# Scan ahead of the output projection in a state-space mixer, with blocks and weight splits moved behind it

### What does this kernel compute?

```python
def mixer(x):                                  # chunked scan, 8 heads of 64, state 128
    z, xBC, dt = split(layernorm(x) @ W_in.T)
    x, B, C = split(silu(conv4(xBC)))
    y = Y_diag + Y_off + x * D                 # inside a chunk, from the state before it, skip
    yg = y * silu(z)
    return yg * rsqrt(mean(yg * yg) + eps) * norm_w @ W_out.T

def ffn(x):                                    # 8 experts, 2 per token, 2 shared ones
    comb = top2_normalized(sigmoid(x @ w_router.T))
    out = sum_e comb[:, e] * ((silu(x @ wg[e].T) * (x @ wu[e].T)) @ wd[e].T)
    return out + sum_j (silu(x @ sg[j].T) * (x @ su[j].T)) @ sd[j].T

x = x + mixer(x)
x = x + ffn(layernorm(x))
```

### What was edited?

Mixer: TensorE issues the new state and the scan ahead of the projection; VectorE makes the residual addition and its statistics behind the copy of the scan, and the second norm behind the next scores; GpSimd gates ahead of the second norm's square root. Drain: blocks 3 and 4 of the first shared pass stand in step 5, and block 0 of the second pass in step 6. Between the two shared experts, VectorE gates one block before the last additions of the first. Weight parts 23 to 26 are split one place earlier, and part 27 among the routed tiles.

```diff
-        ... ((22,), (23,), (24, 25), (26, 27)))
+        ... ((22, 23), (24, 25), (26,), ()))
...
-        EARLY = {3: (0,), 4: (1, 2), 5: (3,), 6: (4,)}
+        EARLY = {3: (0,), 4: (1, 2), 5: (3, 4)}
... GpSimd, mixer
                     if one:
                         rstd_gated(*one)
+                    if c < CH:
+                        gated(b, c)
                     if two:
                         rstd_second(*two)
-                    if c < CH:
-                        gated(b, c)
... ScalarE, routed tiles
-            routed_tile(1, 1, True, (28, 29))
+            routed_tile(1, 1, True, (27, 28, 29))
... VectorE, mixer
                     if one:
                         gated_low(*one)
-                    if two:
-                        add_mixer(*two)
-                        second_stats(*two)
                     if more and c == 3:
                         front_taps(b + 1, 2)
                     if c < CH - 1:
                         new_state(b, c)
                     if c < CH:
                         scanned(b, c)
                     if two:
-                        second_norm(*two)
+                        add_mixer(*two)
+                        second_stats(*two)
                     if three_ and c == 3:
                         second_low(*three_)
                     if nxt:
                         x_dt(*nxt)
                         scores(*nxt)
+                    if two:
+                        second_norm(*two)
                     if three_ and c != 3:
                         second_low(*three_)
... VectorE, shared passes and the first routed tile
-                    if par:
-                        dve.wait_ge(added, TILES * par)
+                    if before_it[0]:
+                        dve.wait_ge(added, TILES)
                     add_shared(*before_it)
...
-            add_shared(0, CH - 1)
-            shared_and_split(1, 0, None, SPLITS[2])
+            shared_and_split(1, 0, (0, CH - 1), SPLITS[2])
...
-            routed_tile(0, True)
+            turned(0)
+            for third in range(PARTS):
+                gated_tile(1, third)
+            part_low_of(6, 3)
+            expert_loaded(2)
+            turned_in(2)
... TensorE, mixer
-                    if two:
-                        project(*two)
                     if c < CH - 1:
                         new_state(b, c)
                     if c < CH:
                         scan(b, c)
+                    if two:
+                        project(*two)
                     if nxt and c == CH - 1:
                         segments(*nxt, 0)
...
                         for i in EARLY.get(c, ())[:1]:
                             gate_up(0, 0, i, (0,))
+                        if c == CH + 2:
+                            gate_up(0, 1, 0, (0,))
...
                         for i in EARLY.get(c, ())[1:]:
                             gate_up(0, 0, i)
+                        if c == CH + 2:
+                            gate_up(0, 1, 0, (1,))
... TensorE, shared passes
-            gate_up(0, 1, 0)
             pe.wait_ge(ygl_ready, TILES)
```

More of the change, by code:

```diff
@@ L218, in program @@
         SPLITS = (((), (), (), (0,)), ((1,), (2,), (3,), ()), ((4, 5), (6, 7), (8, 9), (10, 11)),
-                  ((12, 13), (14,), (15, 16), (17,)), ((18, 19), (), (20,), (21,)), ((22,), (23,), (24, 25), (26, 27)))
+                  ((12, 13), (14,), (15, 16), (17,)), ((18, 19), (), (20,), (21,)), ((22, 23), (24, 25), (26,), ()))
         def part(j, i):
```

### What did one profiled run look like?

One profiled execution on the slowest core, in us unless ns is written; L12 is line 12 of the kernel. 1 busy time (PEld: TensorE's weight loads), 2 busy tenths in 40 slices (PEclk: granted clock), 3 DMA queues, 4 the chain that ended last, 5 costly groups with the idle time before them and its releaser, 6 DMA issues.

```text
span 681.5 us, 12677 instructions
## 1 busy us (share of the span) xinstructions
PE 632.1 (93%) x3888; PEld 549.3 (81%) x3889; DVE 417.4 (61%) x844; ACT 329.1 (48%) x693; POOL 229.1 (34%) x243
## 2 busy tenths in 40 slices
PE   7878989998999888999899999889999999999992
PEld 6666878877877776978788888789999999999992
DVE  4867788878877854677767766654344344434440
ACT  4754673684585443323646545344343444443441
POOL 2015246235416520001773100134264353435421
PEclk9879999999999988999999999999999999999997
DMA  7020000000000002600488786522735545643321
GB/s 243 1 94 23 9 10 17 8 9 9 17 0 17 15 16 106 254 0 2 175 318 314 285 324 201 170 33 45 262 51 144 174 102 207 190 132 54 46 25 22
DMA packets 23108, 70.24 MB, mean 103 GB/s; under 512 B 4032, under 2 KB 15296, under 8 KB 21280
## 3 DMA queue, kind: packets, MB, share of 16 engines
q1 hardware_dynamic: 14560, 59.53, 23.2%
q0 software_dynamic: 8512, 10.26, 9.3%
HBM read 44.54 MB, written 25.24 MB: 102 GB/s over the span
## 4 chain that ended last, share of the span: by engine, by line
PE 58%; DVE 9%; ACT 4%; issue 2%; DMA 2%; DVEq 1%; POOLq 0%; POOL 0%; ACTq 0%
PE bank L1332 16%; PE bank L1334 16%; PE bank L1333 16%; PE bank L1691 3%; DMA whole<-experts_dram 2%; PE bank L1450 2%; DVE gate L986 1%; DVE ring L1218 1%; ACT hh L642 1%; PE bank L1665 1%; DVE hl L988 1%; PE bank L1433 1%; PE bank L1441 1%; PE bank L1490 1%; DVEq L960 1%
## 5 line engine op out<-in xcount | busy, mean ns | idle before, releaser
L517 POOL DMA_INDIRECT out_dram<-ry,slot_rows x39 | 61.8, 1585 | 110.2 <-ACT ry L790 76.8
L1332 PE MATMUL bank<-ring,xsh 128*128 x234 | 86.5, 370 | 3.0 <-DVE xsl L1277 2.7
L1334 PE MATMUL bank<-ring,xsl 128*128 x234 | 83.1, 355 | 0.0
L1333 PE MATMUL bank<-ring,xsh 128*128 x234 | 82.8, 354 | 0.0
L774 ACT ACTIVATE rg<-bank 128x256 f32<-128x256 f32 (+1 forms) x117 | 40.9, 350 | 78.6 <-PE bank L1334 76.5
L1291 DVE TENSOR_TENSOR rh<-rg,bank 128x256 f32<-128x256 f32 (+1 forms) x117 | 44.1, 377 | 54.1 <-ACT rg L774 53.8
L507 POOL DMA_INDIRECT pair<-xn_d,slot_token x39 | 38.3, 983 | 97.6 <-PE bank L1665 68.7
L1281 DVE TENSOR_TENSOR rhl<-bank,rhh 128x512 fp32r<-128x512 f32 x39 | 27.0, 691 | 62.6 <-ACT rhh L779 62.6
L1332 PE MATMUL bank<-x2h,ring 128*128 128x512 f32 (+1 forms) x160 | 64.7, 404 | 0.0
L1333 PE MATMUL bank<-x2l,ring 128*128 128x512 f32 (+1 forms) x160 | 63.7, 398 | 0.0
L1334 PE MATMUL bank<-x2h,ring 128*128 128x512 f32 (+1 forms) x160 | 63.4, 396 | 0.0
(11 more groups left out here) (253 smaller groups left out, 1701.0 us busy)
## 6 DMA issues: line engine op xcount, KB each, us to landing
whole<-experts_dram SPq DMA_DIRECT2D x8, 1920.0 KB, 9.2
split_d<-ring SPq DMA_DIRECT2D x16, 960.0 KB, 6.1
ring<-split_d SPq DMA_DIRECT2D x4, 3840.0 KB, 12.3
ahead_of<-experts_dram SPq DMA_DIRECT2D x2, 1920.0 KB, 12.4
xn_d<-xn SPq DMA_DIRECT2D x16, 128.0 KB, 1.7
out_dram<-res SPq DMA_DIRECT2D x4, 512.0 KB, 9.2
res<-u_dram SPq DMA_DIRECT2D x1, 1536.0 KB, 9.9
w_in_s<-w_in_dram SPq DMA_DIRECT2D x1, 776.0 KB, 7.0
```

Source lines behind the costliest of these rows:

```text
L517: pool.indirect_dma_start(out_d, bass.IndirectOffsetOnAxis(ap=slot_rows[:, n:n + 1], axis=0), ry[:, n % 2, :], None, bounds_check=(TILES + ...
L1332: pe.matmul(out, ah, bh, start=start, stop=False)
L1333: pe.matmul(out, ah, bl, start=False, stop=False)
L1334: return pe.matmul(out, al, bh, start=False, stop=stop)
```

### How long did it take before?

| | |
|---|---|
| times of three runs | 683.73, 690.23, 691.38 us (median 690.23) |
| the profiled execution's own time | 683.24 us, span 681.5 us, mean granted TensorE clock 0.979 |
| TensorE busy | 632.1 us (93%) |
| VectorE busy | 417.4 us (61%) |
| ScalarE busy | 329.1 us (48%) |
| TensorE busy in 140 to 175, 175 to 210, 210 to 245 us (mixer) | 31.84, 33.53, 32.31 us of 35 |
| TensorE busy in 245 to 280 us (drain) | 29.48 us of 35 |

### What happened to the run time?

The kernel now needs 4.8% more time.

The changed kernel took 717.79 us (median of four executions, 713.9 to 719.0) where the kernel before took 688.42 us: a ratio of 1.0478, with a 95% interval of 1.0417 to 1.0539. The direction was forecast; the time lies about 10 us above the range. Ratios use fast executions alone, without those more than 1.5% above the fastest, and so differ a little from the quotient of the medians.

The account below looks back on a forecast made before the run. TensorE was taken to bound the kernel, busy 32 to 34 of every 35 us of the mixer. 14 + 4 - 4 - 1 - 2 = 11 us, added to 687 us, gave 698 us, range 685 to 708 us.

Parts of the forecast that it names:

- The stall of the last chunk: Last chunk of batches 0, 1 and 2: TensorE's transpose waits for the late residual addition, about 4.7 us each, 14 us.
- The clock behind the stall: After each of the three stalls TensorE's clock drops, costing some 1 to 2 us each, 4 us more.
- In most chunks it should not [wait]: Mixer chunks other than the last of batches 0, 1 and 2: the new order seldom makes TensorE wait; small gain.
- The credits: Given back: about 4 us of waits behind the stall, perhaps 1 us of drain, about 2 us where routed tiles begin.
- The rival, that VectorE runs ahead and finishes the taps in time: Each scan 1.4 us sooner lets VectorE finish taps before TensorE needs the transpose; about 681 us; no own chance given.

### Why the direction was right and the size wrong

**What the loss is made of.** The kernel became 4.78% slower, about 33 us of 684 us, and the main cause is VectorE's residual addition, moved behind the convolution taps in the last chunk of three batches. Put back alone in the changed kernel it gave back 2.35 points, 16 us; made late alone in the kernel before it cost 2.72%, 18.6 us. The other half is smaller parts of the same new order. Going back part by part, the ratio fell from 1.0478 to 1.0387 with the projection ahead of the scan again, to 1.0169 with the addition ahead of the taps too, to 1.0118 with the last chunk's second norm ahead of the scores, and to 0.9998 with the whole mixer order of before. In points that is 0.9, 2.2, 0.5 and 1.2; of 684 us, 6, 15, 3.5 and 8 us. The shares depend on the order of the steps, and for the parts of 0.9 and 0.5 points the intervals of neighbouring runs overlap; the lengths of the chunks show them, the times do not.

**Where the sum went wrong.** The forecast was 11 us: 14 us for the late addition (14 of stall and 4 of clock, less 4 of waits hidden behind it), nothing for the rest of the new order in the mixer, and 3 us given back elsewhere. The late addition alone cost 18.6 us. All the rest, put at a gain of 3 us, cost some 14 us.

**The stall of the last chunk: right.** The forecast said that TensorE's transpose of the second norm, which shares a PSUM bank with the projection's sum, would wait for the addition behind 4.04 us of taps and a 0.68 us copy, some 4.7 us in each of three batches. The trace shows 5.38 us; with the addition late alone TensorE waited 4.66 us in the same chunk, which grew from 12.79 to 17.57 us. The Trainium skill, PSUM — Partial Sum Buffer, section "PSUM bank collisions raise a hardware error", has accesses guarded by bank and quadrant, or more simply by bank, rather than by address. This kernel guards by bank; what happens without the wait no run here shows.

**The clock behind the stall: right in kind, a little short in size.** After the 5.38 us wait the granted clock was 0.50 for 4.3 us, that is 1.2 GHz in place of 2.4, which costs about half of that, 2.15 us; 1 to 2 us were forecast. The Trainium skill, TensorE: Matmul & The Clock Gate, section "What's actually happening", names half rate and full rate as the only two states. The granted clock of 0.50 in that stretch agrees, with matmuls of 0.63 us in place of 0.39 us.

**"In most chunks it should not [wait]": wrong, and the largest step that failed.** The forecast put the chunks other than the last at nothing; in the changed kernel they grew by 7.60 us a batch, more than the last chunk's 5.27 us (only 0.71 us of it, in chunk 0, came with the late addition alone). It was argued from one dependency, the addition, and even that one made TensorE wait 0.69 us in chunk 0. Two others were left out. The new state waits for the product with the old state, which VectorE makes behind the work left from the chunk before; before the change, the projection's twelve matmuls stood in front of that wait. With the projection behind, the wait in chunk 1 grew from 1.07 to 1.98 us and was followed by 7.5 us at a mean granted clock of 0.57 (about 7.5 x 0.43 = 3.2 us lost), and chunk 1 went from 15.89 to 20.21 us. With the projection put back alone it took 16.00 us. And the last chunk's second norm, moved behind the scores, met a square root that GpSimd now makes after its gate, once the addition was early again: chunk 0 took 14.51 us with addition and projection both put back, and 11.62 us once that norm and its square root stood in their old places too. The last 1.2 points lie in VectorE's and GpSimd's new order in the other chunks and the drain; which operation there costs them stays open.

**The credits: two wrong, one in part right.** The sum took off 4 us of waits hidden behind the stall, 1 us of the drain and 2 us where the routed tiles begin. With the mixer's order put back and the rest of the change kept, the kernel took 0.9998 of the time before: the drain's waits were the same 3.8 and 1.7 us, and the wait for the token remainders 2.5 us instead of 2.7 us. Of the first 4 us, part did come: the late addition alone lengthened its batch by 5.5 us (61.09 against 55.57 us), though its wait of 4.66 us and 3.4 us at a granted clock of 0.50 make 6.4 us. That is about 0.8 us a batch, an estimated 2.5 us in all.

**The rival, that VectorE runs ahead and finishes the taps in time: wrong.** In the changed kernel TensorE was ready for the transpose at about 156.7 us; the taps began only at 156.90 us, after the segments that ScalarE and VectorE make late in the chunk, so an earlier scan could not help them.

### What carries over to other kernels?

When an engine's program is reordered, take every wait of the engine that bounds the time and ask what stood in front of it: work moved away may have been the cover of a wait that has nothing to do with it. An operation that frees a buffer for the bounding engine should go ahead of the long block of the same in-order engine, not behind it, and that must be checked for each kind of chunk apart, since only the last one had the taps ahead of the addition. The chunk lengths between two starts of one repeated group tell the parts of such a change apart better than totals do.

### What did the runs show of the hardware that was not expected?

A wait of only 1.98 us, in a stretch of 5.5 us of which TensorE was busy 3.52 us, was followed by a fall of the granted clock to a mean of 0.57 over 7.5 us: the scan's 16 matmuls took 2.87 us instead of 1.89 us. Waits of 1.59 and 0.69 us stood in the 10 us ahead of it. After a wait of 1.07 us at the same place in the kernel before, and of 1.45 us one chunk later in the kernel after, the scan took 1.89 us. Which of the waits brought the fall no run tells apart.

The second norm, a VectorE operation of 128 x 256 on SBUF, took 0.40 or 0.41 us in some chunks of the kernel after and 1.13 us in others. Its place in VectorE's order does not decide it, as it stands behind the scores in both cases: at 171.48 us it took 0.40 us, with GpSimd idle, and ten us later 1.13 us beside a GpSimd product:

```profile
180.38 1.76 POOL L437 TENSOR_TENSOR state_d<-state,ecstot 128x512 f32<-128x512 f32 x1
...
181.15 1.13 DVE L972 TENSOR_SCALAR xn<-res,mv,rstd 128x256 f32<-128x256 f32 x1
```

GpSimd's product ends at 182.14 us, just before the norm does at 182.28 us. In the kernel with addition and projection put back, the norm of 1.07 us ends at 155.64 us, just behind this one, which ends at 155.48 us:

```profile
154.45 1.03 POOL L432 TENSOR_TENSOR xdd<-xd,sm 128x512 f32<-128x512 f32 x1
```

The Trainium skill, SBUF — State Buffer, section "SBUF: two separate sides", says that the two engines share one port pair, which a GpSimd operation, or a VectorE operation in a two-port mode or with two SBUF inputs, holds for a whole instruction while the other is blocked. Durations and ends agree with that; no row shows the port itself or the norm's mode.
